# Column one-hots of a graph kernel's projection stage: one comparison for four tiles, or one per tile

## What was changed

The column number of each edge is kept in float32 in place of float16. For each of a group's four tiles, one `tensor_scalar` compares the 320 column numbers with one number per partition, and each of them raises the semaphore. TensorE waits for the semaphore before each tile instead of once a group. Row one-hots are as before.

```diff
-        col16, row16 = sb("col16", [P, LS], F16), sb("row16", [P, LS], F16)
+        col, row16 = sb("col", [P, LS]), sb("row16", [P, LS], F16)
...
                 nc.vector.tensor_tensor(one_r[:, m % NR, :, :], along16[:, 0:P].unsqueeze(1).to_broadcast([P, 4, P]),
                                         row16[:, cut].unsqueeze(2).to_broadcast([P, 4, P]), ALU.is_equal)
-                nc.vector.tensor_tensor(one_c[:, m % NR, :, :], along16[:, 0:CW].unsqueeze(1).to_broadcast([P, 4, CW]),
-                                        col16[:, cut].unsqueeze(2).to_broadcast([P, 4, CW]), ALU.is_equal).then_inc(s_one, 1)
+                for x in range(4):
+                    nc.vector.tensor_scalar(one_c[:, m % NR, x, :], along16[:, 0:CW], col[:, 4 * m + x:4 * m + x + 1], None, ALU.is_equal).then_inc(s_one, 1)
...
-            nc.vector.scalar_tensor_tensor(out=col16[:, :], in0=quarter[:, :], scalar=-float(CW), in1=srcf[:, :], op0=ALU.mult, op1=ALU.add)
+            nc.vector.scalar_tensor_tensor(out=col[:, :], in0=quarter[:, :], scalar=-float(CW), in1=srcf[:, :], op0=ALU.mult, op1=ALU.add)
...
             for m in range(LQ):
-                pe.wait_ge(s_one, m + 1)
                 for x in range(4):
+                    pe.wait_ge(s_one, 4 * m + x + 1)
                     if m >= 1:
                         pe.wait_ge(s_cout, 4 * (m - 1) + x + 1)
```

## What the kernel has to compute

```python
edge_index = jnp.stack([src, dst])
h = relu(_layernorm(x))
x = x + _L0_gnn_ref(h, ...)   # ends: out = segment_sum(alpha * xl[src], dst); return out @ W_up
h = relu(_layernorm(x))
x = x + _L1_gnn_ref(h, W, a, src, dst)
# inside L1: h_prime = segment_sum(e[:, None] * h[dst], src)
```

## Where the time went without the edit

| | |
|---|---|
| median of 3 runs | 2910.82 us (2909.16 to 2912.68) |
| the profiled execution's own time | 2918.1 us |
| its span | 2916.3 us |
| TensorE busy in the span | 2449.7 us (84%) |
| VectorE busy | 1664.1 us (57%) |
| ScalarE busy | 998.2 us (34%) |
| GpSimd busy | 1187.1 us (41%) |

### One profiled run, no edit

The page is one execution under the profiler, slowest core; times in us unless marked ns, Lnnn a source line. Parts: engine busy times, 40 slices in busy tenths (PEclk is TensorE's granted clock), DMA queues, the critical chain, the costliest instruction groups (busy, mean ns, idle before and its releaser), DMA issues. The chain is left out here.

```text
span 2916.3 us, 36988 instructions
## 1 busy us (share of the span) xinstructions
PE 2449.7 (84%) x13188; PEld 1917.7 (66%) x13188; DVE 1664.1 (57%) x2450; ACT 998.2 (34%) x1937; POOL 1187.1 (41%) x1101
## 2 busy tenths in 40 slices
PE   2574666529699797899999999999999999897989
PEld 2563555414356476767888888888877777686877
DVE  7997999899622598342001144444446776676231
ACT  0332555334444432411112244333334444422110
POOL 0686777420371474000777434333326555300000
PEclk8687888759899899999999999999999999999999
DMA  3003555443444322442222455555546666545024
GB/s 101 1 28 96 147 148 148 70 119 104 138 123 138 97 60 80 145 153 76 92 76 91 134 170 170 169 169 167 169 142 181 180 201 186 182 159 192 1 105 128
DMA packets 203724, 367.23 MB, mean 126 GB/s; under 512 B 40347, under 2 KB 101522, under 8 KB 203414
## 3 DMA queue, kind: packets, MB, share of 16 engines
q1 hardware_dynamic: 147392, 223.46, 23.2%
q0 software_dynamic: 55072, 138.94, 18.0%
q10 hardware_dynamic: 1078, 2.47, 0.4%
HBM read 267.06 MB, written 96.18 MB: 125 GB/s over the span
## 5 line engine op out<-in xcount | busy, mean ns | idle before, releaser
L1886 PE MATMUL bank<-r_w_hi,r_hT_hi 128*128 128x512 f32 x1600 | 636.6, 398 | 10.9 <-DVE r_w_lo L1714 5.5
L1888 PE MATMUL bank<-r_w_hi,r_hT_lo 128*128 128x512 f32 x1600 | 627.9, 392 | 0.0
L1887 PE MATMUL bank<-r_w_lo,r_hT_hi 128*128 128x512 f32 x1600 | 627.6, 392 | 0.0
L1629 POOL DMA_INDIRECT r_got<-t_y,r_meta x392 | 400.5, 1022 | 486.4 <-PE bank L1856 335.5
L1758 DVE SCALAR_TENSOR_TENSOR r_got<-r_got,r_weigh,r_g_hi 128x512 fp32r<-128x512 f32 x392 | 277.8, 749 | 256.3 <-ACT r_g_hi L1664 255.6
L1886 PEld LDWEIGHTS bank<-r_w_hi,r_hT_hi 128*128 128x128 f32 x1600 | 303.1, 189 | 83.9 <-issue 12.5
L1888 PEld LDWEIGHTS bank<-r_w_hi,r_hT_lo 128*128 128x128 f32 x1600 | 302.7, 189 | 64.9
L1887 PEld LDWEIGHTS bank<-r_w_lo,r_hT_hi 128*128 128x128 f32 x1600 | 303.5, 190 | 60.3
L1714 DVE TENSOR_TENSOR r_w_lo<-r_stage,r_w_hi 128x512 fp32r<-128x512 f32 x160 | 108.3, 693 | 391.9 <-ACT r_w_hi L1647 391.4
L1283 POOL DMA_INDIRECT t_list<-rec,cell x160 | 215.2, 1345 | 285.9 <-issue 191.8
L1664 ACT ACTIVATE r_g_hi<-r_got,r_weigh 128x512 fp32r<-128x512 f32 x392 | 267.4, 719 | 186.6 <-DMA r_got<-t_y,r_meta 146.9
(11 more groups left out here) (366 smaller groups left out, 4390.5 us busy)
## 6 DMA issues: line engine op xcount, KB each, us to landing
t_y<-r_y SPq DMA_DIRECT2D x160, 256.0 KB, 2.3
r_stage<-in_L_gnn_weight_dram SPq DMA_DIRECT2D x128, 256.0 KB
t_tiles<-u_pairs SPq DMA_DIRECT2D x52, 320.0 KB, 2.6
a_c_in<-t_tiles SPq DMA_DIRECT2D x128, 130.0 KB
m_xrq<-t_xr SPq DMA_DIRECT2D x208, 64.0 KB
t_x<-x SPq DMA_DIRECT2D x20, 512.0 KB, 5.9
t_counts<-a_c_out SPq DMA_DIRECT2D x64, 100.0 KB
q_p<-t_counts SPq DMA_DIRECT2D x10, 640.0 KB, 4.7
```

The source lines that it names most:

```text
L1629: pool.indirect_dma_start(out=got[:, slot, :].bitcast(F32), out_offset=None, in_=t[f"y{f}"][:, :], in_offset=bass.IndirectOffsetOnAxis(ap= ...
L1886: nc.tensor.matmul(ps[s % 4][:, :], hT_hi[:, k, rows], w_hi[:, k, :], start=(k == 0), stop=False)
L1887: nc.tensor.matmul(ps[s % 4][:, :], hT_hi[:, k, rows], w_lo[:, k, :], start=False, stop=False)
L1888: last = nc.tensor.matmul(ps[s % 4][:, :], hT_lo[:, k, rows], w_hi[:, k, :], start=False, stop=(k == KD - 1))
```

## Measured

New time over old: 0.9962, so close to no change.

| | before | after |
|---|---|---|
| median, 10 runs each | 2911.41 us (2908.76 to 2916.65) | 2900.72 us (2896.49 to 2905.10) |
| ratio after to before | | 0.9962, 95% interval 0.9952 to 0.9971 |
| the profiled execution's own time | 2918.1 us | 2900.81 us |
| its span | 2916.3 us | 2899.0 us |

The change made the kernel 10.7 us (0.38%) faster; 2903 had been forecast. The two profiled executions lie 17.3 us apart, partly because the one of before happened to run 7 us above its median.

A forecast was written before the change was run, and what follows sets the result against it. The gain was expected where TensorE waits for VectorE's one-hots: 3.4 us before the first projection product, about 4 at the end, perhaps 0.6 between 742 and 761 us; sum 8, so 2903 us, range 2896 to 2910.

The forecast's parts named there:

- the two places named for the gain: Projection stage: 649.96 to 667.30 us, where VectorE feeds TensorE, 3.4 us; and the stage's end, about 4 us.
- Four comparisons cost 1.0 to 1.2 us in place of 1.4: VectorE's one-hot groups: four 128x320 operations of about 305 ns, back to back, make a group 0.2 to 0.4 us shorter.
- The first 14 groups bring nothing: Up to 640 us VectorE already waits 5.13 us for the gathered table, so shorter groups there gain nothing.
- 3.4 us between the table and the first projection product: 649.96 to 667.30 us: eight groups, 0.3 us each, plus about 1 us of lead from the first tile.
- The full middle brings nothing: From about 673 to 742 us TensorE is full, with one-hots ready ahead, so no gain.
- 0.6 us in the last steps before the end: The steps between 742 and 761 us give perhaps 0.6 us.
- 4 us at the end: VectorE reaches the last addition about 2 us sooner; the last two groups are shorter, handed over by tile: about 4 us.
- GpSimd's issues crowded by more VectorE instructions: Strongest opposite case: short operations crowd GpSimd's table gathers, 28 at 0.4 us more, 11 us late: 2914 us.
- If the short form were no faster per column: Projection stage: case where only the hand-over by tile remains, about 3 us: 2908 us.

The follow-up runs named there:

- run 7: Not a run label: part of "happened to run 7 us above its median", said of the profiled execution of the kernel before.

## Afterwards

### Why the prediction was right

The time of 2900.7 us lies in the range, 2.3 us from the likeliest 2903, and the two places named for the gain were the right ones; several sizes were not. The main cause of the 10.7 us: in two stretches of the projection stage TensorE waited for the one-hots that VectorE builds, 52 groups of four tiles in all, and such a group became 0.55 us shorter (2.0 to 1.46 us). With the short comparisons only in groups 14 to 21 and 44 to 51, where TensorE waits, the kernel ran at 0.9962 of the time before (0.9949 to 0.9975), the same as with all 52.

- **Four comparisons cost 1.0 to 1.2 us in place of 1.4.** Mis-sized: they cost 0.86. The estimate of 305 ns for one was good (297 measured), but in a row they start some 0.22 us apart. So a group saves 0.55 us, not 0.2 to 0.4, and VectorE's sum is 28.7 us by busy time, not 10 to 20. Before, the one comparison of two broadcast tensors took 1485 ns for 1280 columns, 1.16 ns each, and a long `tensor_scalar`, with a single tensor as source, 0.285 ns a column; with the broadcast two-tensor form kept and only cut by tile, four took 1.60 us. The Trainium skill, "VectorE: DVE Perf Modes", "What auto-detection actually checks", has the rule: an operation with all tensors of 16 bits at a step of one, a single source, source and destination in SBUF and their outermost dimensions even or equal runs in the fourfold mode, while a two-tensor operation reaches at most the twofold one, and that only if every tensor has that step. The traces agree: 1.16 ns a column in the broadcast form, 0.285 in the single-source one. Whether the second tensor or its broadcast makes the old form slow was not separated.
- **The first 14 groups bring nothing.** Right: behind them VectorE waits for a table gathered by transfers, and that wait grew from 5.13 to 8.26 us. From the stage's start to the table's first use there were 34.5 us before and 34.1 after, and 32.7 to 34.6 over all eight traces, with no order by the form used in these groups.
- **3.4 us between the table and the first projection product, of which 1 us by handing over the first tile early.** Mis-sized: 4.6 us (27.50 to 22.86), and made up otherwise. From the start of group 14 to the end of group 21 VectorE took 12.54 us in place of 16.95: 4.4 us less, 8 x 0.55. From there to the last of three blocks of sixteen transposes, which stands ahead of the product, TensorE took 0.6 us more (1.28 against 0.71). And that block took 0.8 us less to the product's start (1.02 against 1.82), as it ran at half clock before (1.89 us long) and at full clock after (1.09). This last term was not forecast, and it is not bound to the short comparisons: with the comparisons of before in these groups and the short ones in 0 to 13 and 22 to 43, the block took 1.09 us too, and the stretch 26.70 us, 0.8 less than before. It took 1.09 us in all four traces with short comparisons in these groups and 1.89 to 1.98 us in three of the four without, so whether closer feeding makes full clock likelier there stays open. An earlier block at half clock (1.98 us) cost nothing before, as TensorE waited for VectorE behind it. The hand-over by tile started TensorE on group 14 0.6 us sooner (8.97 us after the table, 9.60 without it), but no run shows that this reached the product.
- **The full middle brings nothing.** Right. It was 0.8 us longer in the trace after. There one step ran in part at half clock and took 1.5 us more; in the trace of before the first products did and took 0.7 us more. The wait for each tile costs 0.08 us a step.
- **0.6 us in the last steps before the end.** The step without transposes went from 8.90 to 8.67 us, twice: 0.5 us.
- **4 us at the end.** Mis-sized slightly: 3.4 us (14.62 to 11.20). VectorE's last addition no longer stood behind prebuilt one-hots: it began 0.03 us after the last product's end instead of 2.1 us, and TensorE's idle 3.73 us became 0.36. ScalarE's last copy so ended 4.0 us sooner after that product (7.16 against 11.15 us); from it to the next stage's first instruction 0.6 us were lost (4.0 against 3.4), and why is open. With the short comparisons in groups 44 to 51 alone this stretch was 11.18 us.
- **GpSimd's issues crowded by more VectorE instructions.** Did not happen: 28 issues took 15.3 us after and 15.0 before, with 20.1 and 20.8 us between them.
- **If the short form were no faster per column, only the hand-over would remain, about 3 us.** This fell. With slow comparisons handed over by tile the ratio was 0.9999 (0.9983 to 1.0015), though four of them took 1.60 us where the one of before took 1.40; with short ones handed over by group it was 0.9963 (0.9949 to 0.9977), no different from the change itself.

In the two traces the stage got 7.7 us shorter (168.30 to 160.60), against a forecast sum of 8. That these lie so close is in part luck: the saving of a group was put too small, a lead of 1 us was added that no run shows at the product, the end was put too large, and half clock, 1.5 us on the path in either trace but at different places, happened to cancel. The other 3 us of the 10.7 were not traced to a place; by the interval the whole gain is 8.4 to 14.0 us. What stays open: with the short comparisons only where TensorE does not wait, the median still came out 5 to 6 us lower (ratio 0.9983, 0.9969 to 0.9996), while its stage was 1.3 us shorter. And the short comparisons in groups 14 to 21 alone and in 44 to 51 alone gave 0.9966 and 0.9961, which together would be nearly twice the whole. By the stretches the gains add up, by whole times of this size they do not. The part of the kernel behind the stage, the same program in all eight traces, took 2130.9 to 2145.6 us with no order by the comparisons, so scatter there is larger than these effects; that it explains the differences of the medians is likely and was not shown.

### What to carry to other kernels

Cut a broadcast comparison of two tensors into single ones with a number per partition where rows of the same trace show that this form is faster per column; compare the spacing of instructions in a row, not their durations. Then count the saving only where the next engine waits for it: here 16 groups of 52 were enough, and the other 36 made the stage 1.3 us shorter, of which 0.8 were a matter of the clock, and VectorE's wait for the table longer (7.89 against 5.13 us). A finer hand-over can be worth its waits only where the consumer idles; in a full stretch here they cost 0.08 us a step. And where the clock changes from one execution to the next, look at what each trace ran at half clock before giving a difference of 1 us to the change.

### What the runs showed of the hardware that had not been expected

- `tensor_scalar` on 128x320 float16 with a float32 number per partition lasts 297 ns, and four in a row start about 0.22 us apart; a `tensor_tensor` of the same shape with broadcast operands (482 ns, median) starts every 0.40 us. The four `tensor_scalar` end 0.94 us after the first starts, less than four durations, so a sum of durations overstates a row.
- A semaphore wait before each of eight matmuls instead of one for four, always already met, made their run 2.60 to 2.61 instead of 2.53 us, in the steps at full clock in the middle, also where the four tiles came from one comparison.
- The same instructions of TensorE ran at either level of the clock in different executions: sixteen transposes took 1.09 us at 2.4 GHz and 1.98 at 1.2 GHz, a pair of products 0.73 and 1.22. In the middle of the stage, where TensorE was busy for over 90% of the time, this made most of the difference between stretches of 90 and 98 us of the same work. A stretch with TensorE busy for all of 12.00 us was granted 0.50 of full speed. And closer feeding alone did not settle it: with TensorE idle only 0.21 us between the groups ahead of it, the first block of transposes took 1.98 us in one trace and 1.09 in another; with 1.29 us idle ahead of the last one, it took 1.89 and 1.09.
